# Reordering the start of a gated cross-attention and butterfly block: normalised rows, stack loads, down half steps, and maxima further ahead

### What does this kernel compute?

```python
def _L0_xattn_ref(query, key, value, key_padding_mask, Wq, bq, Wk, bk, Wv, bv, Wo, bo):
    ...
    scores = jnp.einsum('bhtd,bhsd->bhts', q, k) * scale
    scores = jnp.where(causal_mask[None, None], neg_inf, scores)
    scores = jnp.where(key_padding_mask[:, None, None, :], neg_inf, scores)
    attn = jax.nn.softmax(scores, axis=-1)
    out = jnp.einsum('bhts,bhsd->bhtd', attn, v)
    ...
    return out @ Wo.T + bo

def _L0_ffn_ref(x, W_exp, b_exp, up_weights, up_bias, down_weights, W_con, b_con, down_bias):
    ...
    h = jnp.einsum('bsd,dh->bsh', x, W_exp) + b_exp
    h = butterfly(h, up_weights, D_HIDDEN)
    h = jax.nn.gelu(h + up_bias, approximate=False)
    h = butterfly(h, down_weights, D_HIDDEN)
    y = jnp.einsum('bsh,hd->bsd', h, W_con) + b_con
    return y + down_bias

x = x + jnp.tanh(g_xattn[0]) * _L0_xattn_ref(_layernorm(x, axis=-1), ctx_1024, ctx_1024, mask_BxS2_bf0, ...)
x = x + jnp.tanh(g_ffn[0]) * _L0_ffn_ref(_layernorm(x, axis=-1), ...)
```

### What does the change do?

The first batch's rows are normalised before K's split, on VectorE. The first stack's twelve K rows are issued before its twelve Q rows; before, they alternated in sixes. All 24 down half steps run on GpSimd, twelve of them right after the first sum of keys; `DSA` and `DSD` go, and the load of `W_con` moves to the start of the run. `LEAD`, the number of `SM` units that are worked two groups ahead, goes from 6 to 8. The products `SEL` 1 to 4 and the second batch's `XN` move into the fill of group 0, ahead of the second batch's projections. `XT` of the later batches moves out of the start of a batch into its fill, and for batch 1 the output projection comes ahead of it.

```diff
-LEAD = 6
+LEAD = 8
...
-    dst = steps("DST", 0, 2 * NI)
-    order = [("WT", 0, 1), ("CT", 0, 0), ("PADB", 0, 0), ("LX", 0, 0), ("LV", 0, 0), ("KP", 0, 0),
-             ("WT", 0, 0), ("XN", 0, 0), ("XT", 0, 0), ("QP", 0, 0), ("STK", 0, 0), ("KA", 0, 0),
-             ("PAD", 0, 0), ("GATE", 0, 0), ("LATE", 0, 0), ("WT", 0, 2)]
-    order += steps("EW", 0, 4) + [("FT", 0, 0), ("WT", 0, 3)] + steps("VP", 0, 2) + sel[:1]
-    order += weave(scores_for_max(0), sel[1:3])
-    ahead = scores_for_max(1)
-    order += [("MX", 0, 0)] + ahead[:LAG] + [("MR", 0, 0), ("KP", 0, 1), ("QP", 0, 1), ("KB", 0, 0),
-                                             ("STK", 0, 1), ("ROWS", 0, 0), ("LX", 1, 0), ("LV", 1, 0)]
-    order += weave(ahead[LAG:LEAD], sel[3:5] + [("XN", 1, 0)])
+    dst = steps("DST", 0, 3 * NI)
+    order = [("WT", 0, 1), ("CT", 0, 0), ("LX", 0, 0), ("LV", 0, 0), ("XN", 0, 0), ("KP", 0, 0),
+             ("WT", 0, 0), ("XT", 0, 0), ("PADB", 0, 0), ("QP", 0, 0), ("STK", 0, 0), ("KA", 0, 0)]
+    order += dst[:12] + [("PAD", 0, 0), ("GATE", 0, 0), ("LATE", 0, 0), ("WT", 0, 2)]
+    order += steps("EW", 0, 4) + [("FT", 0, 0), ("WT", 0, 3)]
+    order += weave(scores_for_max(0), steps("VP", 0, 2) + sel[:1])
+    ahead = scores_for_max(1)[:LEAD]
+    order += [("MX", 0, 0)] + ahead[:LAG] + [("MR", 0, 0), ("KP", 0, 1), ("QP", 0, 1), ("STK", 0, 1), ("LX", 1, 0),
+                                             ("ROWS", 0, 0), ("KB", 0, 0)]
...
-    fill[0] = ([("XT", 1, 0), ("CT", 1, 0), ("KP", 1, 0), ("QP", 1, 0), ("STK", 1, 0)] + sel[5:] +
+    fill[0] = (sel[1:3] + [("LV", 1, 0)] + sel[3:5] + [("XN", 1, 0)] + sel[5:] +
+               [("XT", 1, 0), ("CT", 1, 0), ("KP", 1, 0), ("QP", 1, 0), ("STK", 1, 0)] +
                [("KA", 1, 0), ("CM", 0, 0), ("SELB", LOW - 1, 0), ("SELB", LOW - 1, 1)])
...
-    fill[0] = weave(fill[0], dst[:6])
-    fill[1] = weave(fill[1], dst[6:11])
-    fill[2] = weave(fill[2], dst[11:])
+    fill[0] = weave(fill[0], dst[12:14])
+    fill[1] = weave(fill[1], dst[14:16])
+    fill[3] = weave(fill[3], dst[16:18])
+    late = dst[18:]
...
-            first[n] = [("XT", x, 0), ("CT", x, 0)] + f2
-            fill[n] = ([("KP", x, 0), ("QP", x, 0), ("STK", x, 0)] + out +
-                       [("LV", p + 3, 0), ("YN", p, 0), ("MP", b, 0), ("KA", x, 0)] +
-                       (dsd if b == 1 else []))
+            first[n] = [("CT", x, 0)] + f2
+            project = [("XT", x, 0), ("KP", x, 0), ("QP", x, 0), ("STK", x, 0)]
+            fill[n] = ((out + project if b == 1 else project + out) +
+                       [("LV", p + 3, 0), ("YN", p, 0), ("MP", b, 0), ("KA", x, 0)])
+            if b == 1:
+                fill[n] = weave(fill[n], late)
...
-        a, m = attention(n), maxima(n)
+        a, m = attention(n), (ahead[LAG:] if n == 0 else []) + maxima(n)
...
-                    for q in range(2 if b == 0 and i == 0 else 1):
+                    if b == 0 and i == 0:
+                        sp.wait_ge(k_split, 1)
+                        for q in range(2):
+                            for r, (_, part) in enumerate(TERMS):
+                                sp.dma_start(Ks[0][HD * r:HD * (r + 1), 4 * q:4 * q + 4, :],
+                                             kp[64 * q:64 * q + 64, part, :]).then_inc(
+                                                 stack_loaded[0][q], 16)
+                        sp.wait_ge(q_split, 1)
+                        load_first_q(sp, range(len(TERMS)))
```

More of the change, by code:

```diff
@@ L120, in plan @@
            ([("UST", 0, i - 1)] if i else [])]
-    dsd = [s for i in range(NI // 2 + 1) for s in ([("DSA", 0, i)] if i < NI // 2 else []) +
-           ([("DSD", 0, i - 1)] if i else [])]
     ub = steps("UB", 0, NI)
-    fill[0] = ([("XT", 1, 0), ("CT", 1, 0), ("KP", 1, 0), ("QP", 1, 0), ("STK", 1, 0)] + sel[5:] +
+    fill[0] = (sel[1:3] + [("LV", 1, 0)] + sel[3:5] + [("XN", 1, 0)] + sel[5:] +
+               [("XT", 1, 0), ("CT", 1, 0), ("KP", 1, 0), ("QP", 1, 0), ("STK", 1, 0)] +
                [("KA", 1, 0), ("CM", 0, 0), ("SELB", LOW - 1, 0), ("SELB", LOW - 1, 1)])
     fill[1] = (weave(steps("DTR", 0, 2) + ub, [("VM", 0, 0), ("C1", 0, 0)] + steps("VP", 1, 2)) +
-               [("KP", 1, 1), ("QP", 1, 1)] + [("MP", 0, 0)] + ust[:6])
-    fill[2] = [("STK", 1, 1)] + ust[6:] + [("KB", 1, 0)] + steps("BASE", 0, NT)
-    fill[3] = (steps("UT", 0, 4) + [("XL", 2, 0), ("XL", 3, 0), ("CM", 1, 0), ("VM", 1, 0)] +
+               ust[:6] + [("MP", 0, 0)])
+    fill[2] = ust[6:] + [("KP", 1, 1), ("QP", 1, 1), ("KB", 1, 0)] + steps("BASE", 0, NT)
+    fill[3] = ([("STK", 1, 1)] + steps("UT", 0, 4) + [("XL", 2, 0), ("XL", 3, 0), ("CM", 1, 0), ("VM", 1, 0)] +
                [("LX", 2, 0), ("LX", 3, 0), ("LV", 2, 0), ("XN", 2, 0)])
-    fill[0] = weave(fill[0], dst[:6])
-    fill[1] = weave(fill[1], dst[6:11])
-    fill[2] = weave(fill[2], dst[11:])
+    fill[0] = weave(fill[0], dst[12:14])
+    fill[1] = weave(fill[1], dst[14:16])
+    fill[3] = weave(fill[3], dst[16:18])
+    late = dst[18:]
     for b in range(1, NB):
@@ L141, in plan @@
         if more:
-            first[n] = [("XT", x, 0), ("CT", x, 0)] + f2
-            fill[n] = ([("KP", x, 0), ("QP", x, 0), ("STK", x, 0)] + out +
-                       [("LV", p + 3, 0), ("YN", p, 0), ("MP", b, 0), ("KA", x, 0)] +
-                       (dsd if b == 1 else []))
+            first[n] = [("CT", x, 0)] + f2
[4 more added lines that the diff above has]
+                fill[n] = weave(fill[n], late)
             fill[n + 1] = (steps("VP", x, 2) + steps("BASE", b, NT) +
-                           (steps("DB", 0, 4) if b == 1 else []) +
-                           [("KP", x, 1), ("QP", x, 1), ("YT", p, 0), ("XN", x + 1, 0)][:3 + (x + 1 < NB)])
+                           [("KP", x, 1), ("QP", x, 1)] + (steps("DB", 0, 4) if b == 1 else []) +
+                           [("YT", p, 0), ("XN", x + 1, 0)][:1 + (x + 1 < NB)])
             fill[n + 2] = [("STK", x, 1), f1[:NI // 2], ("KB", x, 0), f1[NI // 2:]]
@@ L166, in plan @@
     f2 = steps("F2", p - 1, NT)[1:]
-    order += [("PV", p, 3 * HG - 1), f2[0], ("NM", p, HG - 1), ("OT", p, 0)]
-    order += steps("OP", p, NT) + [("LV", p + 3, 0), ("YN", p, 0)] + f2[1:] + [("YT", p, 0)]
+    order += [("PV", p, 3 * HG - 1), f2[0], ("NM", p, HG - 1), ("OT", p, 0)] + steps("OP", p, NT)
+    order += [("LV", p + 3, 0), ("YN", p, 0)] + f2[1:] + [("YT", p, 0)]
     order += steps("F1", p, NI) + steps("F2", p, NT)
@@ L306, in flamingo_block @@
         loaded = {n: sem("ld_" + n) for n in
-                  ("ident", "w0", "w1", "w2", "w3", "bv", "rows", "cols", "cols2", "mask", "select", "wexp", "wcon", "wlow",
+                  ("ident", "w0", "w1", "w2", "w3", "bv", "rows", "cols", "cols2", "mask", "iota", "select", "wexp", "wcon", "wlow",
                    "wtop0", "wtop1", "stage79", "gate")}
@@ L328, in flamingo_block @@
         value_const, wexpT_ready = sem("value_const"), sem("wexpT_ready")
-        ones_ready, down_mid = sem("ones_ready"), sem("down_mid")
+        ones_ready = sem("ones_ready")
         first_ready = sem("first_ready")
         up_scaled, up_mixed = sem("up_scaled"), sem("up_mixed")
-        down_scaled, down_mixed = sem("down_scaled"), sem("down_mixed")
         rows_added = sem("rows_added")
@@ L373, in wait_stack, with load_first_q @@
                             16 * (2 * len(TERMS) + 1 + (2 if b < 2 else 0)))
+        def load_first_q(eng, rows_of):
+            for q in range(2):
+                for r in rows_of:
+                    eng.dma_start(Qs[0][HD * r:HD * (r + 1), 4 * q:4 * q + 4, :],
+                                  qp[64 * q:64 * q + 64, TERMS[r][0], :]).then_inc(
+                                      stack_loaded[0][q], 16)
         def bias_of(name, b, i):
@@ L423, in _ @@
             load("mask", pad_u8, mask[:, 0:T])
-            load("mask", iota, iota_in)
+            load("iota", iota, iota_in)
             load("wexp", wexp[:, :, :], W_exp.rearrange("(c p) n -> p c n", p=P))
@@ L433, in _ @@
                          src[k].rearrange("(t q u) a c -> q t (u a c)", t=NI, u=1 << k))
+            load("wcon", Wd[:, :, :], W_con.rearrange("(t p) d -> p t d", p=P))
             def load_wtop(w):
@@ L457, in _ @@
                         load("rows", rows[:, r, :], src.partition_broadcast(P))
-                    load("rows", ob[:, 0, :], dn_b.partition_broadcast(P))
-                    load("wcon", Wd[:, :, :], W_con.rearrange("(t p) d -> p t d", p=P))
+                    load("rows", mp[:, 1, :], dn_b.partition_broadcast(P))
                 elif name == "ROWS":
@@ L490, in _ @@
                     sides = ((Ks[b % 2], kp, k_split, 1), (Qs[b % 2], qp, q_split, 0))
-                    for q in range(2 if b == 0 and i == 0 else 1):
+                    if b == 0 and i == 0:
+                        sp.wait_ge(k_split, 1)
+                        for q in range(2):
+                            for r, (_, part) in enumerate(TERMS):
```

(20 more changed lines are left out.)

### What did one profiled run look like?

How to read it: one execution, slowest core, us unless ns; L and a number is a source line. 1 busy time by engine, 2 the same in 40 slices (tenths; PEclk the granted TensorE clock), 3 DMA queues, 4 the chain that set the end, 5 groups by cost and what they waited for, 6 DMA issues and landing times.

```text
span 496.6 us, 6519 instructions
## 1 busy us (share of the span) xinstructions
PE 408.9 (82%) x2012; PEld 229.1 (46%) x2012; DVE 286.3 (58%) x988; ACT 209.8 (42%) x354; POOL 167.3 (34%) x293
## 2 busy tenths in 40 slices
PE   5388969798658586789899978889999699698997
PEld 2264432563115244443357645333676343257556
DVE  3448867658997688755355594943656933314101
ACT  3240252138726356345554243454533566442320
POOL 8602039858992012322321121423211511220200
PEclk9667768599557597989899997898999799999999
DMA  8615699704610138009200091090000000000001
GB/s 256 89 49 163 170 143 181 112 1 58 73 44 24 63 59 114 2 1 119 54 11 14 23 131 40 3 128 3 11 24 11 3 0 2 2 12 11 22 1 42
DMA packets 30431, 28.13 MB, mean 57 GB/s; under 512 B 6706, under 2 KB 29688, under 8 KB 30268
## 3 DMA queue, kind: packets, MB, share of 16 engines
q1 hardware_dynamic: 29084, 26.60, 29.7%
q0 software_dynamic: 768, 0.59, 0.8%
q10 hardware_dynamic: 544, 0.52, 0.3%
HBM read 12.62 MB, written 2.10 MB: 30 GB/s over the span
## 4 chain that ended last, share of the span: by engine, by line
PE 57%; DVE 18%; ACT 6%; DMA 6%; SPq 6%; issue 4%; POOL 2%; ACTq 0%; DVEq 0%; POOLq 0%
PE ps_misc L1266 12%; PE ps_misc L1276 11%; PE ps_oacc L1239 6%; PE ps_st L1219 6%; PE ps_misc L1060 5%; PE ps_sm L1195 5%; SPq L500 5%; DMA stack<-mparts 4%; PE ps_misc L1089 4%; PE ps_misc L1100 4%; DVE ps_sm L916 3%; ACT probs L758 2%; DVE rest L865 2%; DMA cols<-in_L_xattn_bq_dram 1%; ACT L758 1%
## 5 line engine op out<-in xcount | busy, mean ns | idle before, releaser
L916 DVE CUSTOM_DVE_ANT_0 ps_sm<-ps_sm,tri 128x384 f32<-128x384 f32 (+3 forms) x256 | 120.2, 514 | 64.1 <-PE ps_sm L1195 62.9
L632 POOL TENSOR_SCALAR_AFFINE_SELECT probs<-probs 128x256 f32<-128x256 f32 (+1 forms) x160 | 59.7, 378 | 248.3 <-ACT probs L758 245.0
L758 ACT ACTIVATE probs<-ps_st 128x512 f32<-128x512 f32 x160 | 90.0, 595 | 90.4 <-PE ps_st L1219 88.9
L1219 PE MATMUL ps_st<-stack 100*128 100x512 bf16 (+3 forms) x256 | 66.4, 335 | 26.8 <-DMA stack<-mparts 19.1
L1195 PE MATMUL ps_sm<-stack 97*128 97x384 bf16 (+3 forms) x256 | 69.4, 338 | 8.2 <-DVE rowmax L916 8.1
L1266 PE MATMUL ps_misc<-xnT,Wu 128*128 128x512 f32 x128 | 58.8, 604 | 4.0 <-ACT hT L775 3.4
L1276 PE MATMUL ps_misc<-Wd,hT 128*128 128x256 f32 x256 | 57.7, 381 | 0.8 <-ACT hT L775 0.8
L1239 PE MATMUL ps_oacc<-probs,Vs 128*32 128x256 f32 (+3 forms) x512 | 51.3, 501 | 1.8 <-POOL probs L632 1.6
L1276 PEld LDWEIGHTS ps_misc<-Wd,hT 128*128 128x128 f32 x256 | 48.0, 190 | 9.2 <-ACT hT L775 1.7
L1219 PEld LDWEIGHTS ps_st<-stack 100*128 100x128 bf16 x256 | 24.2, 105 | 52.0 <-DMA stack<-mparts 20.8
L1195 PEld LDWEIGHTS ps_sm<-stack 97*128 97x128 bf16 x256 | 23.8, 104 | 52.5 <-issue 24.4
(11 more groups left out here) (147 smaller groups left out, 575.1 us busy)
## 6 DMA issues: line engine op xcount, KB each, us to landing
stack<-kp SPq DMA_DIRECT2D x42, 128.0 KB
stack<-qp SPq DMA_DIRECT2D x42, 128.0 KB
ctxA<-in_ctx_dram SPq DMA_DIRECT2D x8, 512.0 KB, 4.7
X<-in_x_dram SPq DMA_DIRECT2D x4, 512.0 KB, 4.9
out_dram<-ob SPq DMA_DIRECT2D x16, 128.0 KB, 1.7
Wu<-in_L_ffn_W_exp_dram SPq DMA_DIRECT2D x1, 1024.0 KB, 8.8
Wd<-in_L_ffn_W_con_dram SPq DMA_DIRECT2D x1, 1024.0 KB, 10.1
stack<-kp SPq DMA_DIRECT2D x12, 64.0 KB, 2.6
```

Source lines behind the costliest of these rows:

```text
L632: pool.affine_select(out=v, in_=v, compare_op=ALU.is_ge, fill=0.0, base=0, pattern=[[0, nblk], [1, P]], channel_multiplier=-1).then_inc(ma ...
L758: act.activation(probs[:, T * (n % P_RING):T * (n % P_RING) + T], ST[n % ST_RING][:, :], ACT.Exp, scale=SCALE).then_inc(exp_done, 1)
L916: ins = dve.tensor_tensor_reduce(out=SM[n % SM_RING][:, at:at + w], in0=SM[n % SM_RING][:, at:at + w], in1=tri[:, T - w:T], scale=1.0, sca ...
L1219: ins = pe.matmul(ST[n % ST_RING][:, at:at + w], Ks[b % 2][0:KROWS + 4, h, P * kt:P * kt + P], Qs[b % 2][0:KROWS + 4, h, P * kt:T], start= ...
```

### How long did it take before?

| | |
|---|---|
| time, median of 3 runs | 496.5 us (495.75 to 497.11) |
| the profiled execution | 498.35 us, span 496.6 us |
| TensorE matmul busy | 408.9 us (82% of the span) |
| VectorE busy | 286.3 us (58%) |
| ScalarE busy | 209.8 us (42%) |
| GpSimd busy | 167.3 us (34%) |
| chain that ended last | PE 57%, DVE 18%, ACT 6%, DMA 6%, SyncE's queue 6%, issue 4%, GpSimd 2% |

### What did the forecast say?

It took the front to be bound by a chain of short dependent steps, then SyncE's queue as second limit. About 10 us from maxima waits and 9 from normalised-row waits: 496.5 - 19 gives 477.5 us, range 467 to 489 us.

### What happened to the run time?

The kernel now needs 2.9% less time.

| | before | with the change |
|---|---|---|
| time, median | 496.81 us (495.75 to 497.88, 4 runs) | 481.19 us (479.9 to 483.04, 4 runs) |
| ratio to before | | 0.9706, 95% interval 0.9665 to 0.9747 |
| profiled execution: span | 496.6 us | 479.3 us |
| mean granted TensorE clock | 0.866 | 0.893 |

The account below looks back on a forecast made before the run.

Parts of the forecast that it names:

- about 10 us of the 19.1 us: Scores' waits for row maxima: maxima issued before the twelve stack loads in three batch starts return about 10 us.
- two units more lead: SyncE's queue: maxima two units further ahead, with later steps moved back, go out before the twelve loads; within the 10 us.
- the front: Start of the run: normalising before K's split starts transposes about 4 us sooner, and Q's rows come as much sooner.
- the selection products: First group: the products move in and add little, since TensorE and VectorE wait there.
- 9 us of the 19.8 us: Transposes' waits for normalised rows: 9 us return, 4 at the front, the rest at batch 1's and 2's later transposes.
- the half steps move to a stretch in which GpSimd was idle: GpSimd: twelve half steps, some 33 us, move to an idle stretch; no gain of their own in the sum.
- the feared doubling beside VectorE: Slower side: twelve half steps take twice as long, delaying masks on GpSimd; about 503 us, chance of slower 0.06.
- the four pairs of half steps: ScalarE and VectorE: taking these pairs from them is worth little.

### Why was the prediction right in its direction and wrong in several terms?

The forecast was 477.5 us, a gain of 19 us in a range of 467 to 489 us; 481.19 us, a gain of 15.6 us, was measured.

The main cause of the gain is the order on SyncE's queue. In the kernel before, in the first group of batches 0, 1 and 2, the twelve loads of the next batch's stack were issued ahead of the three small loads of row maxima that the next scores wait for. With nothing changed in that kernel but these three places of the queue, it took 485.39 us against 496.25 us (ratio 0.9781, 0.9721 to 0.9842), a gain of 10.9 us where the whole change gave 15.6. The second cause, which the prediction had not priced, is that twelve of GpSimd's half steps of the down butterfly now run as one block at the start of its list: with the half steps spread among the masks again the changed kernel took 485.98 us, at a ratio of 0.9816 against 0.9706. These prices don't add up to the total, since the parts act on the same waits. Not explained by any run is that TensorE is 8.8 us less busy for the same matmuls, at a mean granted clock of 0.893 against 0.866; with the queue alone reordered it was 0.7 us less busy.

Point by point:

- Forecast: about 10 us of the 19.1 us for which TensorE waits for row maxima come back, as the maxima are issued ahead of the twelve loads in three places. The step held, though not in all three places. The waits fell to 4.2 us, and the order alone gave 10.9 us, but the place in group 0 gave none of it: with only the queue reordered group 3, of the sixteen groups of heads 0 to 15, ended at 174.7 us against 173.1 us, and group 8 at 295.3 us against 306.5 us.
- Forecast: two units more lead (score units for the maxima that are worked two groups ahead, 8 against 6), with steps moved back, bring the maxima ahead of the loads. True, but not all: with the lead back at 6 and that queue order kept, the changed kernel took 484.95 us, at a ratio of 0.977 against 0.9706, so the distance itself gave some 3 to 4 us more, which the trace shows by the end of group 3.
- Forecast: the front, in which the first batch's rows are normalised ahead of K's split, gives 4 us, since Q's rows come that much sooner. This step failed in its second half. The transposes of the normalised rows start 5.2 us sooner (15.87 against 21.02 us) and Q's split comes 6.3 us sooner, as VectorE's timelines show, before and after:

```profile
29.52 0.69 DVE L870 TENSOR_TENSOR qp<-rest,qp 128x512 bf16<-128x512 f32 x1
```

```profile
23.25 0.69 DVE L872 TENSOR_TENSOR qp<-rest,qp 128x512 bf16<-128x512 f32 x1
```

  But K's twelve loads now fill the queue ahead of Q's. The chain of waits of the changed kernel (start us, length us, what):

```profile
18.15 1.37 DVE rowsrc L841
19.54 0.62 SPq L494
20.20 0.66 SPq L504
...
27.94 0.59 SPq L379
...
31.12 2.58 DMA stack<-qp
33.75 1.03 PE ps_sm L1183 x3
```

  The padding row, now later on VectorE, holds the queue until 19.54 us; K's loads take it from 20.20 to 27.9 us; Q's first load goes out at 27.94 us, where it went out at 30.24 us before. So 2.3 of the 6.3 us were left, and TensorE waited 5.1 us for Q's stack. With the front put back as before, the first scores for maxima began 2.0 us later and the first group ended 2.2 us later. How much of that reaches the end stays open: the time was 483.42 us, which makes the front worth 0.8 us by the profiled executions, 2.2 us by medians and 3.7 us by the ratios to the kernel before (0.978 and 0.9706, with intervals that touch).
- Forecast: the selection products, matmuls that fold the butterfly stages, move into group 0 and add little, since TensorE and VectorE wait there. By the rows this step failed as well. The first transposed scores begin at 52.7 us instead of 62.0 us, in part because the products no longer stand ahead of them, but group 0 ends at 103.0 us against 102.6 us. TensorE's timeline of the changed kernel in group 0:

```profile
61.39 2.15 PE L1141 MATMUL ps_misc<-hT,Vs 8*128 8x128 f32 x8 [5.10 <-DVE stack L1006]
...
64.44 3.97 PE L1141 MATMUL ps_misc<-hT,Vs 4*128 4x256 f32 x8
...
70.15 3.94 PE L1141 MATMUL ps_misc<-hT,Vs 2*128 2x512 f32 x4
...
74.57 3.94 PE L1141 MATMUL ps_misc<-hT,Vs 2*128 2x512 f32 x4
```

  and the windows of before and after (window, length, busy us of PE, PEld, DVE, ACT and POOL, granted clock, DMA share, GB/s):

```profile
60.00:80.00 20.00, 15.27 (x61) 7.05 (x60) 13.96 (x54) 9.25 (x16) 9.38 (x15) 0.74 1.09 165
```

```profile
60.00:80.00 20.00, 18.61 (x44) 7.75 (x44) 11.86 (x48) 3.77 (x6) 4.91 (x10) 0.50 1.02 174
```

  TensorE is without work for 5.10 us until 61.39 us and busy from there to the end of the window. The clock stands at 0.50, the 1.2 GHz level, for the whole window, where it was 0.74 before, and the products run at that clock. That the products eat the front's lead is read from these rows; no run moved them alone.
- Forecast: 9 us of the 19.8 us for which TensorE waits for normalised rows come back, 4 of them the front's. Over-sized. The waits fell by 16.1 us, but a wait is not time at the end: with batch 2's transposes back at the start of batch 1's first group, 4.3 us of it returned, and the kernel took 482.66 us, 0.9 to 1.8 us more, which lies within the intervals. With the front's 0.8 to 3.7 us that makes some 2 to 5 us for this term; the place of batch 1's transposes was not tried alone.
- Forecast: the half steps move to a stretch in which GpSimd was idle, with no gain of their own in the sum. The move held: the twelve ran from 24.5 to 57.3 us, each operation 0.7 to 1.3 us, the 33 us that were forecast, and the feared doubling beside VectorE did not come. The price was missed: about 5 us, through the sum of keys and the rows' additions that stood behind half steps in group 2 and started 6 to 7 us sooner without them.
- Forecast: the four pairs of half steps taken from ScalarE and VectorE are worth little. Not tried alone; the two engines are 4.5 and 2.2 us less busy.

So that the total came near is partly luck: an over-sized term for the normalised rows, the front in it, was made up by the half steps and by the distance of the lead, which had no term of their own.

### What carries over to other kernels?

Look on every in-order list, a DMA-issuing one too, for a long block of work that nothing needs yet standing ahead of a short step on which the next stage waits; turn the two, and price the block by how long the short step, once it is ready, still waits for the queue, and by the transfers ahead of it. Here, at the start of batch 2, that was 2.3 us of a block that took 8.2 us to issue, and 4.2 us in the transfers. Do not add up waits as if they were time: here 31.0 us of waits went and 15.6 us of time came back, since a chain that is cut in one place is often held again a few steps on. When a producer is made earlier, follow its result through the next queue before pricing it.

### What was not expected of the hardware?

A load of 4 KB, with a median of 1.7 us from issue to landing, took 5.93 and 7.04 us behind twelve loads of 128 KB on the same queue. So that order cost 4 to 5 us in the transfers beside 2.1 to 2.3 us for which the maxima, once ready, waited to be issued. After a gap of 5.10 us, from 56.3 to 61.4 us, TensorE was busy without a break to 80 us, for most of that time with matmuls that contract over 2 to 8 partitions, and its granted clock stayed at 0.50; from 60 to 80 us of the kernel before it was 0.74. Whether the gap or these matmuls kept it there, no run here shows.
